# Expert weights loaded in pieces within the last batch, table and first rows ahead, and two loops written out: attention with a routed MLP on one core

## The chip, the cores and the metric

The kernel runs on 1 core of a Trainium2 chip. The metric is the time on the device in microseconds, as the median of several runs. The profile is one execution, taken by the hardware profiler; its times are counted from the start of its span.

## The reference

The input x is 16 sequences of 512 tokens with 256 channels (8192 tokens). Each row is layer-normalised to xn. One branch is self-attention with 16 heads of 16 channels, a clipped relative position bias (129 distances), softmax and an output projection. The other is a routed MLP with 16 experts of width 128, two a token, and a shared one:

```python
xn = _layernorm(x, axis=-1)
s = attention(xn)                      # scores + relative bias, softmax, values, out_w
router_logits = sigmoid(xn @ gate_w + gate_b)
values, indices = top_k(router_logits, k=2); values /= sum(values)
expert = lambda e: (silu(xn @ wg[e]) * (xn @ wu[e])) @ wd[e]
g = silu(xn + shared(xn) + values[0] * expert(indices[0]) + values[1] * expert(indices[1]))
x = x + s * g
```

All of it is float32.

## The kernel before

The program has four stages, and each engine has its own list of instructions; they meet through semaphores that an instruction raises and another engine waits for.

The first stage normalises, computes the router and ranks the tokens by expert. Every token takes two slots of a table; a table of 144 blocks of 128 slots results, every block with one expert.

The second stage is attention. `bodies` (L299) runs over 16 batches of four quarters (four heads each, a `Step`); all of it is written out. In a step TensorE does 16 score units (`scores_T`, the last matmul in L751), the row maxima for the next quarter, and the bias terms for the one after that. Its inputs lie in the big SBUF buffer `arena`: `win` holds one window of bias rows per quarter, 4 x 4096 floats a partition. The maxima go by way of POOL: ScalarE casts them (L1129, `mrow`), POOL issues four small DMAs (L630, L634) and TensorE's next step waits for these. POOL also scatters the token numbers into the table in DRAM (`scatter`, L612 to 623: three copies, two indirect DMAs a tile; two buffers, so every tile waits for the landing of the one before the last) and stores the attention rows (`store_attention`, L642). In the last batch SP loads no further operands after its second quarter. After the last step come two more: they finish the last weighing of values and project the last batch's output (L850, L859).

The third stage is the expert MLP over 144 blocks. SP loads the weights of 16 experts and the shared one (`wgu`, gate and up side by side; `wdn`) with 51 DMAs of 128 KB into `arena`, over the windows, so it first waits for the last score and the last maximum (L521, L522). POOL reads the table (`order`, L678), then gathers 128 rows a block by an indirect DMA into one of four buffers `xs` (L689); a buffer is free when TensorE has turned its rows. A block on TensorE, `mlp_block` (L975), is: gate and up of block n (L951, 4 matmuls), turn the rows of block n + 2 (L943, 2), turn the hidden rows of block n - 1 (L957, 1), down of block n - 2 (L962, 2). The weights are addressed by a register that `expert` (L966) loads from the table `block_e`. ScalarE copies the turned rows (L1140), applies silu (L1145) and copies the turned hidden rows (L1150); VectorE multiplies (L1492) and copies the result (L1497); SP stores it (L551). Every 8 blocks SP also loads 512 KB of x into `kept`.

`mlp_block` on TensorE runs in rounds of 8 slots; registers don't outlive a round:

```python
if slot == 0:
    of_block[0] = expert(n)
...
hidden(n, u, of_block[slot])
if slot < 2 and not (isinstance(n, int) and n < 2):
    of_block[slot - 2] = expert(n - 2)
if slot < ROUND - 1:
    of_block[slot + 1] = expert(n + 1)
```

The fourth stage combines: for each of 64 tiles POOL gathers two expert rows a token (L703), ScalarE loads the tile's columns, TensorE computes the shared MLP (L1010 and on), VectorE sums, multiplies by the attention row (loaded by SP, L540) and adds x.

`rounds` (L318) and `pairs` (L352) emit the third and fourth stage on SP, TensorE, ScalarE and VectorE: the first and the last round are written out, and those between are one hardware loop (`Fori`), over 8 blocks on TensorE and SP, 4 on VectorE, 2 on ScalarE. POOL's lists are written out throughout.

Of the kernel before, what the change touches and what calls it, by code (L numbers as in the profile page):

```python
# [34 lines left out]
P = 128  # L35
# [4 lines left out]
NQ = HEADS // QH  # L40
FFN_I = 128
# [6 lines left out]
XS = 4  # L48
LS = 8
ZERO_RUN = 1024  # L50
PARTS_DMAS = 3 * 16
EPITCH = 256
# [3 lines left out]
def build(nc, x, wqkvT, bqk, bv, woT, bo, relT, relrep, gw, gb, swg, swu, swd, ewg, ewu, ewd, out):  # L56
# [3 lines left out]
    NT = NTOK // P  # L60
# [22 lines left out]
    with ExitStack() as ctx:  # L83
# [120 lines left out]
        at = 0  # L204
        wgu, at = carve(win_flat, at, (KT, NE + 1, 2 * FFN_I))
        wdn, at = carve(win_flat, at, (NE + 1, D))
        xs, at = carve(win_flat, at, (XS, D))
        xsT, at = carve(win_flat, at, (2, KT, P))
        egate, at = carve(win_flat, at, (2, FFN_I))
        hid, at = carve(win_flat, at, (2, FFN_I))  # L210
        hidT, at = carve(win_flat, at, (2, P))
        ysb, at = carve(win_flat, at, (XS, D))
        cy2, at = carve(win_flat, at, (XS, D))
        cout, at = carve(win_flat, at, (XS, D))
        cs, at = carve(win_flat, at, (LS, D))
# [102 lines left out]
        def rounds(eng, total, emit, size=XS):  # L318

            assert total % size == 0 and total >= size  # L320
            for u in range(size):
                emit(u, u, 0)
            if total > 2 * size:
                with eng.Fori(1, total // size - 1) as i:
                    for u in range(size):
                        emit(size * i + u, u, i)
            if total > size:
                for u in range(size):
                    emit(total - size + u, u, total // size - 1)

# [21 lines left out]
        def pairs(eng, total, emit):  # L352

            for u in range(2):
                emit(u, u, 0)
            if total > 4:
                with eng.Fori(1, total // 2 - 1) as i:
                    for u in range(2):
                        emit(2 * i + u, u, i)
            if total > 2:  # L360
                for u in range(2):
                    emit(total - 2 + u, u, total // 2 - 1)

# [58 lines left out]
        def _(sp):  # L422
# [48 lines left out]
            def emit(s):  # L471
# [28 lines left out]
                if s.p0:  # L500
                    for half in range(2):
                        hs = slice(half * HI // 2, (half + 1) * HI // 2)
                        sp.wait_ge(S("e_done"), HI * (s.G + 3) + (half + 1) * HI // 2)
                        alone(sp)

                        wait(sp, S(f"win{s.p1q}_{half}"), 48 * (s.p1b + 1) if s.p1 else 0)
                        sp.dma_start(bias_d[s.p0q % 2, hs].rearrange("h p c -> p h c")[:, :, 0:NREL],
                                     bias_sb[:, half]).then_inc(S(f"bias_out{half}"), 16)

            def rows_stored():  # L510
# [9 lines left out]

            sp.wait_ge(S("st_done"), 16 * NQ * NB)  # L521
            sp.wait_ge(S("max_done"), HI * NQ * NB)  # L522
            w = S("mlp_in")
            for e in range(NE):
                for side, src in ((0, ewg), (1, ewu)):
                    sp.dma_start(wgu[:, :, e, side * FFN_I:(side + 1) * FFN_I],
                                 src[e].rearrange("(k p) i -> p k i", p=P)).then_inc(w, 16)
                sp.dma_start(wdn[:, e], ewd[e]).then_inc(w, 16)
            for side, src in ((0, swg), (1, swu)):
                sp.dma_start(wgu[:, :, NE, side * FFN_I:(side + 1) * FFN_I],  # L530
                             src.rearrange("(k p) i -> p k i", p=P)).then_inc(w, 16)
            sp.dma_start(wdn[:, NE], swd).then_inc(w, 16)

            for k in range(2):
                sp.wait_ge(S(f"s_out{k}"), 16 * NT // 2)
            sp.wait_ge(S("exp_done"), 16 * NQ * NB)
# [4 lines left out]

            for n in range(LS):
                load_tile(n, n)

            def store_y(n, slot, i):
                u = slot % XS
                if slot == 0 and not isinstance(n, int):
                    sp.dma_start(kept[:, bass.ds(i - 1, 1)].rearrange("p b j d -> p (b j) d"), x_rows[i - 1]).then_inc(S("x_kept"), 16)
                sp.wait_ge(S("y_ev"), n + 1)
                alone(sp)  # L550
                sp.dma_start(eout_d[rows_of(n)], ysb[:, u]).then_inc(S(f"y_out{u}"), 16)  # L551

            assert NBLK // (2 * XS) - 2 == NB
            rounds(sp, NBLK, store_y, 2 * XS)

            def store_tile(n, slot, i):
                u = slot % XS
                sp.wait_ge(S("out_done"), n + 1)
                alone(sp)
                sp.dma_start(out_flat[rows_of(n)], cout[:, u]).then_inc(S(f"out{u}"), 16)  # L560
                if not isinstance(n, int) or n + LS < NT:
                    load_tile(n + LS, slot)
# [8 lines left out]
        def _(pool):  # L571
# [72 lines left out]
            def emit(s):  # L644
                if s.proj:
                    for c in range(3):
                        if c == 2 and s.p1:
                            store_maxima(s)
                        split_low(s, c)
                spread_rows(s)  # L650
                if s.oproj:
# [3 lines left out]
                if s.oproj:  # L655
                    store_attention(s, (4, 5))

            def spread_rows(s):
                if (isinstance(s.b, int) and s.b < 0) or s.after:
                    return  # L660
                if isinstance(s.b, int) and s.b == 0 and s.qd < 2:
                    return
                tiles = range(s.G - 2 + min(s.qd, 2), s.G - 1 + min(s.qd + 1, 2)) if s.last else [s.G - 2]
                for t in tiles:
# [3 lines left out]
            def scatter_ready():  # L668
                pool.wait_ge(S("routed"), 1)
                pool.wait_ge(S("order_zeroed"), 16)  # L670

            assert NT == NQ * NB
            bodies(pool, emit, {3: scatter_ready})


            for k in range(4):
                pool.wait_ge(S(f"scatter{k // 2}_{k % 2}"), 16 * NT // 2)
            pool.dma_start(order[:], order_d.rearrange("(p b) c -> p (b c)", p=P)).then_inc(S("order_in"), 16)  # L678
            pool.wait_ge(S("order_in"), 16)
            for u in range(2):  # L680
                pool.wait_ge(S(f"xn_out{u}"), 16 * NB // 2)
            pool.wait_ge(S("st_done"), 16 * NQ * NB)
            pool.wait_ge(S("max_done"), HI * NQ * NB)
            for n in range(NBLK):
                u = n % XS
                if n >= XS:
                    pool.wait_ge(S(f"xs_in{u}"), 16 * (n // XS))
                    pool.wait_ge(S("xs_turned"), n - XS + 1)
                g.indirect_dma_start(xs[:, u], None, xn_d,  # L689
                                     bass.IndirectOffsetOnAxis(ap=order[:, n:n + 1], axis=0)).then_inc(S(f"xs_in{u}"), 16)  # L690
            for u in range(XS):
# [16 lines left out]
        def _(pe):  # L708
# [259 lines left out]
            pe.wait_ge(S("mlp_in"), 16 * 3 * (NE + 1))  # L968
            pe.wait_ge(S("op_ev"), NT)
            pe.wait_ge(S("nrm_done"), NQ * NB)  # L970
# [628 lines left out]
```

## Time and profile before

| | |
|---|---|
| median of 3 runs | 2189.39 us (2186.61 to 2191.99) |
| profiled execution | 2195.46 us |
| its span | 2193.7 us |
| TensorE busy | 1850.4 us (84%) |
| VectorE busy | 1598.2 us (73%) |
| ScalarE busy | 909.2 us (41%) |
| POOL busy | 719.7 us (33%) |
| DMA | 481.72 MB, mean 220 GB/s |

Engines are PE (TensorE's matmuls), PEld (its weight loads, beside the matmuls), DVE (VectorE), ACT (ScalarE), POOL and SP; a q behind a name means the engine's sequencer or queue. Register loads, branches and semaphores don't count as busy. PEclk is the granted share of TensorE's full clock. The idle time before an instruction is put down to what ended it; "issue" means that the profile shows nothing that it waited for.

### The profile page before, as it was taken

The numbers are of one execution on the slowest core, as the hardware profiler recorded it, in microseconds if no ns is written. First come the engines' busy times: TensorE is split into PE (matmuls) and PEld (weight loads), VectorE is DVE, ScalarE is ACT, GpSimd is POOL, SyncE is SP. The second block draws the span as 40 slices with busy tenths as digits, with TensorE's granted clock in tenths as the row PEclk, the third lists the DMA queues.
The fourth block names the chain that finished last, engine by engine and source line by source line (L and its number), as shares of the span: only waits on it lengthen the run. The fifth ranks groups of instructions, "written<-read, shape, count | busy, mean of one in ns | idle before, by whom it ended". The sixth has DMA issues, their size and how long they took to land.

```text
span 2193.7 us, 46361 instructions
## 1 busy us (share of the span) xinstructions
PE 1850.4 (84%) x13796; PEld 1176.0 (54%) x13797; DVE 1598.2 (73%) x5890; ACT 909.2 (41%) x1958; POOL 719.7 (33%) x1043
## 2 busy tenths in 40 slices
PE   4517899999999999998999989899998588888765
PEld 2303555555555555555555555555555466666554
DVE  6887888788887888887788888788874233333777
ACT  2202444444444444444444444444445233333333
POOL 2201222223222233222223322222332444443776
PEclk8657999999999999999999999899999799999999
DMA  9948899888988988897898988789881655556887
GB/s 312 333 111 214 223 245 234 235 234 232 243 232 226 247 235 248 226 241 208 221 246 241 244 227 232 207 231 251 232 218 39 211 153 166 165 152 158 240 253 217
DMA packets 504263, 481.72 MB, mean 220 GB/s; under 512 B 42146, under 2 KB 473586, under 8 KB 504066
## 3 DMA queue, kind: packets, MB, share of 16 engines
q1 hardware_dynamic: 447938, 408.02, 67.7%
q0 software_dynamic: 28448, 44.76, 7.9%
q10 hardware_dynamic: 27680, 26.52, 3.9%
q8 instruction: 99, 1.62, 0.3%
q14 instruction: 98, 0.80, 0.1%
HBM read 278.64 MB, written 199.89 MB: 218 GB/s over the span
## 4 chain that ended last, share of the span: by engine, by line
PE 48%; DVE 20%; DMA 12%; issue 12%; POOL 6%; SPq 1%; ACT 1%; DVEq 0%; POOLq 0%; ACTq 0%
PE bank L775 9%; PE bank L747 7%; PE bank L801 7%; DMA kept<-mrow 7%; PE bank L951 6%; DVE dump L1379 5%; PE bank L751 4%; PE bank L962 3%; DMA arena<-expert_out,idx 3%; DVE mrest L1378 3%; PE bank L824 2%; DVE columns L1400 2%; DVE bias_sb L1391 2%; PE bank L943 2%; PE bank L750 2%
## 5 line engine op out<-in xcount | busy, mean ns | idle before, releaser
L1114 ACT ACTIVATE kept<-bank 128x512 f32<-128x512 f32 x1024 | 607.1, 597 | 809.2 <-PE bank L751 797.4
L1378 DVE TENSOR_REDUCE mrest<-bank 128x1 f32<-128x256 f32 x1024 | 431.0, 421 | 193.2 <-PE bank L775 130.7
L1379 DVE CUSTOM_DVE_ANT_0 dump<-bank,arena 128x256 bf16<-128x256 f32 x1024 | 424.8, 415 | 0.0
L775 PE MATMUL bank<-kept 96*128 96x128 bf16 (+4 forms) x3072 | 372.7, 264 | 12.5 <-DVE mwin L1379 11.8
L747 PE MATMUL bank<-ident,arena 128*128 128x128 f32 x1536 | 354.0, 285 | 0.9 <-ACT kept L1114 0.9
L1391 DVE SCALAR_TENSOR_TENSOR bias_sb<-tri,bank 128x129 f32<-128x129 f32 x1024 | 286.1, 348 | 60.1 <-PE bank L790 58.9
L603 POOL TENSOR_TENSOR parts<-columns,parts 128x512 bf16<-128x512 f32 x96 | 111.5, 1162 | 628.5 <-DVE parts L1402 628.2
L747 PEld LDWEIGHTS bank<-ident,arena 128*128 128x128 f32 x1536 | 193.5, 142 | 205.4 <-issue 110.5
L775 PEld LDWEIGHTS bank<-kept 96*128 96x128 bf16 (+1 forms) x3072 | 196.8, 102 | 180.0 <-issue 116.4
L750 PE MATMUL bank<-kept 98*128 98x64 bf16 (+3 forms) x1024 | 282.2, 276 | 0.0
L751 PE MATMUL bank<-kept 98*128 98x448 bf16 (+3 forms) x1024 | 281.8, 275 | 0.0
L801 PE MATMUL bank<-kept,vals 128*17 128x512 f32 x2048 | 277.0, 613 | 0.7 <-ACT kept L1114 0.7
L790 PE MATMUL bank<-rel_ops,kept 96*128 96x129 bf16 (+1 forms) x1088 | 131.4, 227 | 89.7 <-DVE bias_sb L1391 68.5
L747 PE MATMUL bank<-swap,arena 128*128 128x128 f32 x512 | 145.5, 284 | 54.1 <-DMA kept<-mrow 53.9
L689 POOL DMA_INDIRECT arena<-xn_rows,order x144 | 137.1, 952 | 158.3 <-PE bank L943 121.7
L1492 DVE TENSOR_TENSOR arena<-arena,bank 128x128 f32<-128x128 f32 x208 | 59.5, 286 | 151.8 <-ACT arena L1145 120.8
L951 PE MATMUL bank<-arena 128*128 x576 | 151.4, 386 | 11.5 <-issue 11.3
L630 POOL DMA_DIRECT2D kept<-mrow x128 | 68.3, 538 | 264.2 <-ACT mrow L1129 261.5
L622 POOL DMA_INDIRECT row_of_slot<-sidx x128 | 127.8, 998 | 74.4 <-POOL sidx L618 50.3
L703 POOL DMA_INDIRECT arena<-expert_out,idx x128 | 127.6, 997 | 53.6 <-issue 32.0
L790 PEld LDWEIGHTS bank<-rel_ops,kept 96*128 96x128 bf16 (+1 forms) x1088 | 70.8, 99 | 133.4 <-DVE bias_sb L1391 82.9
L1145 ACT ACTIVATE arena<-bank 128x128 f32<-128x128 f32 x208 | 57.8, 278 | 170.2 <-PE bank L951 145.4
(148 smaller groups left out, 2662.5 us busy)
## 6 DMA issues: line engine op xcount, KB each, us to landing
arena<-bias_rows SPq DMA_DIRECT2D x128, 768.0 KB, 9.1
kept<-qk_parts SPq DMA_DIRECT2D x192, 384.0 KB, 7.7
bias_rows<-bias_sb SPq DMA_DIRECT2D x128, 516.0 KB
qk_parts<-parts SPq DMA_DIRECT2D x96, 384.0 KB
qk_parts<-parts SPq DMA_DIRECT2D x96, 256.0 KB
expert_out<-arena SPq DMA_DIRECT2D x144, 128.0 KB
arena<-bias_rows SPq DMA_DIRECT2D x256, 64.0 KB, 8.8
qk_parts<-parts SPq DMA_DIRECT2D x96, 128.0 KB
```

Source lines behind the costliest of these rows:

```text
L689: g.indirect_dma_start(xs[:, u], None, xn_d, bass.IndirectOffsetOnAxis(ap=order[:, n:n + 1], axis=0)).then_inc(S(f"xs_in{u}"), 16)
L747: pe.matmul(bank[:, c0:c0 + P], rows, one, is_transpose=True, start=i == 0, stop=True, skip_group_check=i > 0)
L750: pe.matmul(bank[:, 0:split], k[:, 1, h, J0:J0 + P], q[:, 0:split], start=False, stop=True, skip_group_check=True)
L751: mm = pe.matmul(bank[:, split:L], k[:, 0, h, J0:J0 + P], q[:, split:L], start=False, stop=True, skip_group_check=True)
L775: mm = pe.matmul(bank[to, c0:c0 + m], q[:, h, rows], k[:, X, h, j0:j0 + m], start=True, stop=True)
L790: mm = pe.matmul(bank[to, c * NREL:(c + 1) * NREL], q[:, h * L + rows.start:h * L + rows.stop], rel_ops[:], start=True, stop=True)
L801: mm = pe.matmul(OT[32 * h:32 * h + HD + 1, :], vals[:, J, qd * QH + h], probs[:, J % 2, h], start=J == 0, stop=J == TB - 1)
L951: mm = pe.matmul(ps[2 + u][:, 0:2 * FFN_I], xsT[:, u, k], w, start=k == 0, stop=k == KT - 1)
L1114: a.activation(probs[:, J % 2, h], ST[un % 2][:, :], ACT.Exp).then_inc(S("exp_done"), 1)
L1378: v.tensor_reduce(mrest[:, un:un + 1], FB[un % 3][:, EPITCH:L], AX.X, ALU.max)
L1379: v.tensor_tensor_reduce(dump[:, un % 2, 0:EPITCH], FB[un % 3][:, 0:EPITCH], win[:, s.p1q, window_at(un), 0:EPITCH], 1.0, -3.4028234663852 ...
L1391: v.scalar_tensor_tensor(bias_sb[:, half, k], tri[:], e[:, 0:1], e, ALU.mult, ALU.add).then_inc(S("e_done"), 1)
```

## The change

There are three parts. The weights' buffer is laid out by expert, `xs` moves out of the windows' region, and each of the last batch's quarters (and the step behind it) loads the weights that fit into the window which the quarter before has read: experts 0 to 7 gate and up in the first free window, 8 to 15 in the second, the shared expert's and 14 down matrices in the third, the last three down matrices in the fourth. POOL finishes the scatters within the first two quarters of the last batch (three tiles each, behind the maxima), reads the table in the third and gathers the first four blocks in the fourth. SP's wait for the attention rows and its first eight tile loads move from ahead of the expert blocks to the ninth block; TensorE no longer waits for the last attention rows. And `rounds` and `pairs` become Python loops, so that the third and fourth stage are written out.

```diff
-        wgu, at = carve(win_flat, at, (KT, NE + 1, 2 * FFN_I))
+        wgu, at = carve(win_flat, at, (NE + 1, KT, 2 * FFN_I))
+        wgu_end = at
+        wgu = wgu.rearrange("p e k i -> p k e i")
         wdn, at = carve(win_flat, at, (NE + 1, D))
-        xs, at = carve(win_flat, at, (XS, D))
...
+        WINDOW = HI * EPITCH
+        assert at <= NQ * WINDOW
+        xs, at = carve(win_flat, NQ * WINDOW, (XS, D))
...
         def rounds(eng, total, emit, size=XS):
-            for u in range(size):
-                emit(u, u, 0)
-            if total > 2 * size:
-                with eng.Fori(1, total // size - 1) as i:
-                    for u in range(size):
-                        emit(size * i + u, u, i)
-            if total > size:
+            for i in range(total // size):
                 for u in range(size):
-                    emit(total - size + u, u, total // size - 1)
+                    emit(size * i + u, u, i)
...
+                if s.last and s.qd >= 1 or s.after and s.qd == 0:
+                    load_weights(s)
+
+            def load_weights(s):
+                q = s.G - 1 - NQ * (NB - 1)
+                sp.wait_ge(S("st_done"), 16 * s.G)
+                sp.wait_ge(S("max_done"), HI * s.G)
+                w = S("mlp_in")
+                def mine(end):
+                    return q * WINDOW < end <= (q + 1) * WINDOW
+                for e in range(NE + 1):
+                    if mine((e + 1) * KT * 2 * FFN_I):
+                        for side, src in ((0, swg if e == NE else ewg[e]), (1, swu if e == NE else ewu[e])):
+                            sp.dma_start(wgu[:, :, e, side * FFN_I:(side + 1) * FFN_I],
+                                         src.rearrange("(k p) i -> p k i", p=P)).then_inc(w, 16)
+                for e in range(NE + 1):
+                    if mine(wgu_end + (e + 1) * D):
+                        sp.dma_start(wdn[:, e], swd if e == NE else ewd[e]).then_inc(w, 16)
...
             def store_y(n, slot, i):
                 u = slot % XS
+                if n == LS:
+                    for k in range(2):
+                        sp.wait_ge(S(f"s_out{k}"), 16 * NT // 2)
+                    for m in range(LS):
+                        load_tile(m, m)
...
-                spread_rows(s)
+                if not s.last:
+                    spread_rows(s)
                 if s.oproj:
                     store_attention(s, (2, 3))
                 if s.p1 and not s.proj:
                     store_maxima(s)
                 if s.oproj:
                     store_attention(s, (4, 5))
...
+                if s.last:
+                    spread_rows(s)
+                if s.last and s.qd == 2:
+                    load_order()
+                if s.last and s.qd == 3:
+                    pool.wait_ge(S("order_in"), 16)
+                    for n in range(XS):
+                        gather_rows(n)
...
-                tiles = range(s.G - 2 + min(s.qd, 2), s.G - 1 + min(s.qd + 1, 2)) if s.last else [s.G - 2]
+                tiles = range(s.G - 2 + 2 * s.qd, s.G + 1 + 2 * s.qd) if s.last else [s.G - 2]
...
             pe.wait_ge(S("mlp_in"), 16 * 3 * (NE + 1))
-            pe.wait_ge(S("op_ev"), NT)
             pe.wait_ge(S("nrm_done"), NQ * NB)
```

`load_order` holds the four scatter waits and the table's DMA that stood behind the last batch; `gather_rows` holds the body of POOL's gather loop, which now runs from block 4 on.

## Rows read from the trace of the kernel before

**Rows 1.** The page: span, shares of the chain that ended last, one instruction queue.

```profile
span 2193.7 us, 46361 instructions
...
q8 instruction: 99, 1.62, 0.3%
...
PE 48%; DVE 20%; DMA 12%; issue 12%; POOL 6%; SPq 1%; ACT 1%; DVEq 0%; POOLq 0%; ACTq 0%
```

**Rows 2.** Busy time by window: two quarters, the gap, expert blocks, last gathers.

```profile
core 0: us, PE busy (x) PEld busy (x) DVE busy (x) ACT busy (x) POOL busy (x), PEclk, DMA share, GB/s
1636.49:1660.07 23.58, 22.98 (x176) 14.11 (x174) 14.14 (x58) 10.80 (x20) 6.59 (x13) 0.93 0.38 97
1660.07:1678.97 18.90, 16.86 (x152) 9.88 (x150) 12.41 (x54) 10.20 (x19) 4.87 (x12) 1.00 0.03 9
...
1702.48:1723.95 21.47, 0.01 (x2) 0.01 (x1) 0.85 (x2) 0.00 (x0) 5.53 (x7) 0.57 0.99 298
1723.95:1729.55 5.60, 5.48 (x17) 4.15 (x18) 0.29 (x1) 2.81 (x6) 2.85 (x3) 0.51 0.37 112
1729.55:2014.34 284.79, 249.83 (x1280) 192.14 (x1278) 101.43 (x285) 111.62 (x427) 130.36 (x137) 1.00 0.55 158
2020.39:2185.71 165.32, 114.67 (x562) 84.08 (x560) 117.93 (x307) 59.05 (x187) 126.62 (x128) 0.99 0.80 237
```

**Rows 3.** The chain that ended last around the gap: start, us, what.

```profile
1677.05 1.51 DMA kept<-mrow
...
1718.45 4.61 DMA arena<-in_swd
```

**Rows 4.** Timeline about the gap: start, us, engine, line, [idle before <-releaser].

```profile
1698.76 3.72 PE L859 MATMUL bank<-wo_sb,o2T 128*128 128x256 f32 x16 [0.86 <-ACT o2T L1125]
...
1708.36 1.09 POOL L642 DMA_DIRECT2D attn_out<-s_sb  x2 [5.95 <-issue]
...
1718.00 0.95 POOL L689 DMA_INDIRECT arena<-xn_rows,order  x1 [0.30 <-issue]
...
1719.08 3.66 SPq L540 DMA_DIRECT2D arena<-attn_out  x8
...
1725.49 1.28 ACT L1145 ACT_TABLE_LOAD   x1
```

**Rows 5.** DMA issues, 1600 us to the end: KB each, median us to landing.

```profile
arena<-xn_rows,order POOLq DMA_INDIRECT x144, 3.1
...
row_of_slot<-sidx POOLq DMA_INDIRECT x12, 5.3
...
order<-row_of_slot POOLq DMA_DIRECT2D x1, 72.0 KB, 4.3
```

**Rows 6.** Timeline of TensorE: its turns of hidden rows, one a block.

```profile
1744.59 0.27 PE L957 MATMUL bank<-ident,arena 128*128 128x128 f32 x1
...
1754.80 0.27 PE L957 MATMUL bank<-ident,arena 128*128 128x128 f32 x1
1758.55 0.27 PE L957 MATMUL bank<-ident,arena 128*128 128x128 f32 x1
1760.90 0.27 PE L957 MATMUL bank<-ident,arena 128*128 128x128 f32 x1
...
1988.58 0.27 PE L957 MATMUL bank<-ident,arena 128*128 128x128 f32 x1
...
1998.73 0.27 PE L957 MATMUL bank<-ident,arena 128*128 128x128 f32 x1
2001.59 0.27 PE L957 MATMUL bank<-ident,arena 128*128 128x128 f32 x1
2003.66 0.27 PE L957 MATMUL bank<-ident,arena 128*128 128x128 f32 x1
...
2014.34 0.30 PE L957 MATMUL bank<-ident,arena 128*128 128x128 f32 x1
```

**Rows 7.** Instructions of two lines: durations in ns, min/median/max.

```profile
L966 PEldq TENSOR_LOAD <-block_e x178: 296/304/761, 1723.1 to 2010.5; - x178
...
L324 PEldq COMPARE_BRANCH x22: 83/215/238, 1754.8 to 2161.8; - x22
```

## The prediction: how it was worked out before the result

> **What bounds the kernel now.** I read the page first. The span is 2193.7 us, and the chain that ended last is TensorE work for 48% of it and "issue", an engine that waits for nothing shown, for 12% [rows 1]. That is a mean over four stages, so next I cut the span at the edges that the change touches. The reader is to see in [rows 2] that from 1702.48 to 1723.95 TensorE does nothing for 21.47 us, while the DMA engines run at a share of 0.99; that the next 5.60 us run at a granted clock of 0.51 (1.2 GHz); that the expert blocks take 284.79 us at clock 1.00; and that in the two quarters before the gap the DMA share is 0.38 and 0.03. The chain of waits says what ends the gap: the last expert weight, which the queue issues at 1718.45 and which takes 4.61 us to land [rows 3]. So this gap is a transfer that starts late, not one that is slow.
>
> For the expert blocks I read when TensorE starts each block's turn of the hidden rows (line 957, one a block from the second on) [rows 6]. In a loop of eight blocks this period is (1988.58 - 1744.59) / 15 = 16.27 us. At the back edge two blocks take 3.75 and 2.35 us (1754.80 to 1758.55 to 1760.90). The last eight blocks are already written out, so the trace shows what straight-line code costs: the edge into them takes 2.86 and 2.07 us (1998.73, 2001.59, 2003.66) and the others some 1.63.
>
> **The change, part by part.** The executed run took 2195.46 us, 1.76 more than its span; the median of the runs shown is 2189.39, so 6.07 lower. The sum is made on the executed run.
>
> A. *Weights in pieces.* 51 DMAs of 128 KB go from behind the last score to the last batch: 16 in its second quarter, 16 in the third, 16 in the fourth, 3 after. SP issues a tile load in 3.66 / 8 = 0.46 us [rows 4], so 16 take 7.3 us, hidden beside quarters of 23.58 and 18.90 us and a shorter last one [rows 2]. The last three follow the last score: the chain's weight landed 4.61 us after its issue in a saturated DMA [rows 3], so they should land by about 1699. TensorE ends the output projection at 1698.76 + 3.72 = 1702.48 [rows 4], so the weights are no longer last. The table and the first four rows must not take their place on POOL: the last scatter is issued by about 1674 (E), lands 5.3 us later, the table takes 4.3, four gathers 4 x 1.25 and the last lands in 3.1 [rows 4, 5]: near 1692, 10 us early. TensorE then starts after one register load of 0.30 us [rows 7], at 1702.8 in place of 1723.95: -21.15 us (ends -19 and -21.5). If that cover were gone, each us that the table is later than 1702 is a us lost.
>
> B. *First blocks at full clock.* The granted clock was 0.57 in the gap and 0.51 in the 5.60 us behind it, 5.48 of them busy [rows 2]: about 2.7 us lost. Two things take its place. ScalarE's table load of 1.28 us [rows 4] now lies on the first block's path. The fifth gather stands behind POOL's last store of attention rows, which was issued at 1708.36 after 5.95 us idle [rows 4]; without the weights' traffic I expect some 1706, landing at 1709, 1 us after the third block asks. I take -1.5 (ends -2.7 and +1).
>
> C. *Expert blocks written out.* What is removed is the branch, the loop counters and the arithmetic on registers for wait values. What stays is in the function that the diff leaves alone: slot 0 of each eight still loads its expert number ahead of its first matmul and slots 0 and 1 load two more, at a median of 0.304 us each [rows 7]. So the edge shrinks and does not vanish. A written-out round is 2.75 + 2.07 + 6 x 1.63 = 14.6 us, the 2.86 less 0.11 of the branch's 0.215 [rows 6, 7]. First round 14.15, sixteen at 14.6, last as now 2014.34 - 2003.66 = 10.68: 258.4 + 0.6 for register loads that last up to 0.76 us, 259 in place of 284.79: -25.8 (ends -28 and -20).
>
> What the queue gains there: at the ninth block SP waits for the attention rows (long stored) and issues eight tile loads, 3.66 us now at the stage's start [rows 4], ahead of the row load and the store of block 8. Behind that store waits VectorE's result of block 12, some 6.5 us later. The loads' 1 MB and the 512 KB row load fill about that: +1 (0 to +2).
>
> D. *Last stage written out.* POOL sets its pace: 128 gathers, 126.62 of 165.32 us busy [rows 2]. Undisturbed, one follows another after 0.95 + 0.30 = 1.25 us [rows 4]: 127 x 1.255 = 159.4. Loop edges on VectorE are part of the 5.9 us above that. I take -3.5 (ends 0 and -5.9).
>
> E. *The last batch.* POOL moves six scatters into two groups of three, behind the maxima. The third of a group waits for the first to land (5.3 us [rows 5]). The second group begins with the third quarter, at 1660 [rows 2]; a scatter takes POOL some 3.5 us (three copies, two indirect issues), so 3.5 + 5.3 + 3.5 and a little for traffic end it near 1674. Behind it waits the maxima's DMA, and TensorE on that: it is on the chain at 1677.05, with 1.51 us to land [rows 3], after four POOL issues of half a us. If the weights slow that small DMA to the scatters' 5.3 us, two steps pay 3.8 each. But each quarter's 2 MB is issued in its first 8 us, and the maxima come some 15 us in. I take +0.5 (0 to +5).
>
> Here the Trainium skill speaks against the change. "DMA: Bandwidth & Descriptors", section "Issuing engines are not separate DMA queues", says that DMAs from SP, ACT and POOL run on the same 16 engines and interleave whichever engine started them. By that, the moved weights slow POOL's maxima in the last batch, which is the +5 end; the trace agrees that traffic slows landings, since the scatters' median there is 5.3 us.
>
> Sum: -21.15 - 1.5 - 25.8 + 1 - 3.5 + 0.5 = -50.45. Executed run 2145.0, median 2189.39 - 50.45 = 2139 us, 2.3% less.
>
> **The rivals.**
> 1. *The branch is the whole edge.* Then all blocks run at 1.63 us: 17 x 8 x 1.63 + 10.68 = 232.4, 26.6 us less than in C: 2112. For it: the edge's blocks are slow only there. Against: the edge that falls through to straight-line code still takes 2.86 + 2.07. The Trainium skill, "Runtime: NRT & Kernel Launch", section "Instruction fetch mechanics", says that a taken branch breaks sequential prefetch, a reason to unroll fully; by it this rival would hold, but the branch is in the trace at a median of 0.215 us, against it.
> 2. *Straight-line code gives only the branch back.* The 16 branches return 0.215 each, 3.4 us, and the last stage nothing: C and D come to -3.4 in place of -29.3, so 2165. For it: the register loads are TensorE's own and stay. Against: 16.27 against 14.6 in the same trace.
> 3. *Slower: instruction fetch.* A loop is fetched once, written-out blocks continuously. of POOL's 5.95 us idle before 1708.36, put down to issue in a saturated DMA [rows 4], half may have been a fetch: 3.0 us. The page counts 99 instruction pieces of 16 KB, nearly all before the loops, one in 17 us [rows 1]; at that rate the last two stages' 425 us need 25. At 3.0 us each on TensorE's path that is +75: 2214. It decides from 2.0 us each (50.45 / 25). Against: the last batch is straight-line code fed by the same pieces, and TensorE is busy for 22.98 of 23.58 us of a quarter there [rows 2].
>
> **How the numbers follow.** Forecast 0.76, rival 1 0.08, rival 2 0.11, rival 3 0.05. The parts' ends give -58 to -31: 2131 to 2158. Rival 1 and 3 stay outside (0.13); the upper end goes to 2166 to take in rival 2 and the lower to 2128 for a step that gains from both. This kernel's measurement can't tell less than 0.3% (6.6 us) from no change. Faster 0.95; within 0.3% 0.01; slower 0.04, nearly all of it rival 3.
>
> **What would show it.** A: no idle stretch over 3 us on TensorE after the output projection, first weights issued near 1640, the first expert row turned near 1703. B: clock 1.00 in the first blocks. C: rounds of 14.6 us with two slow blocks each; rounds of 13.0 would be rival 1, of 16 rival 2. D: gathers every 1.26 us. E: the last batch's score steps as long as before. The prediction is wrong if the table's load or the first gathers land after 1703, if written-out blocks show idle stretches that no semaphore ends, or if the maxima's DMA in the last batch lands later than 2 us.

## The result and the profile after

The changed kernel takes 2136.1 us (median of 4 runs, 2134.94 to 2138.97) against 2188.18 us before: a ratio of 0.9761, 95% interval 0.9745 to 0.9778. It is 52.1 us faster; 2139 was forecast. Its profiled execution took 2135.47 us, span 2133.7.

The page of the changed kernel, against [rows 1]: span, the instruction queue, the shares of the chain that ended last.

```profile
span 2133.7 us, 44211 instructions
...
q8 instruction: 115, 1.88, 0.4%
...
PE 51%; DVE 21%; issue 11%; DMA 9%; POOL 7%; SPq 1%; ACT 1%; POOLq 0%; DVEq 0%; ACTq 0%
```

The chain has three points less DMA and three more TensorE: the waiting has gone, the work stayed. The q8 queue fetched 115 pieces, 16 more than before.

Busy time by window of the changed kernel, in the columns of [rows 2]: two quarters of the last batch, last score to first turned row, then to the first turned hidden row, all expert blocks, 5 us behind the ninth block and the 5 us that follow, the last stage's gathers.

```profile
1618.91:1642.50 23.59, 23.02 (x176) 14.17 (x174) 14.13 (x58) 10.80 (x20) 9.24 (x20) 0.93 0.77 197
1642.50:1661.34 18.84, 16.87 (x153) 9.90 (x151) 12.41 (x54) 10.20 (x19) 9.49 (x17) 1.00 0.45 125
1675.25:1684.68 9.43, 6.36 (x37) 4.44 (x37) 1.53 (x4) 2.31 (x5) 1.11 (x2) 1.00 0.17 51
1684.68:1687.97 3.29, 2.95 (x18) 2.19 (x17) 1.13 (x3) 2.58 (x6) 0.96 (x3) 1.00 0.27 95
1687.97:1955.34 267.37, 248.84 (x1279) 199.43 (x1278) 101.30 (x285) 110.66 (x427) 133.62 (x141) 0.98 0.61 175
1715.00:1720.00 5.00, 1.02 (x6) 0.69 (x5) 0.62 (x2) 0.59 (x2) 1.85 (x2) 0.86 0.88 292
1720.00:1725.00 5.00, 5.00 (x14) 3.81 (x14) 1.14 (x3) 1.08 (x4) 0.90 (x1) 0.50 0.18 61
1960.94:2125.61 164.67, 113.45 (x564) 83.41 (x562) 117.49 (x307) 59.33 (x187) 125.97 (x128) 1.00 0.79 238
```

The gap of 21.47 us is gone, and from the last score to the first turned hidden row the clock is 1.00. The third row still holds the output projection. The blocks lost 17.42 us, the gathers 0.65. The quarters are as long as before, with a DMA share of 0.77 and 0.45 in place of 0.38 and 0.03. The sixth and seventh rows are a new hole inside the expert blocks: TensorE is busy for 1.02 of 5 us and then runs at a granted clock of 0.50, the level of 1.2 GHz.

The two profiled spans split at the same instructions (us). "Attention" runs from the first score's start to the last score's end; here the last batch is taken out and has a row of its own.

| stretch | before | after | difference |
|---|---|---|---|
| attention without the last batch | 1423.2 | 1407.5 | -15.7 |
| last batch | 78.54 | 77.69 | -0.9 |
| last score to first turned row | 31.06 | 9.43 | -21.6 |
| to the first turned hidden row | 5.60 | 3.29 | -2.3 |
| expert blocks | 284.79 | 267.37 | -17.4 |
| to the first last-stage gather | 6.05 | 5.60 | -0.5 |
| gathers | 165.32 | 164.67 | -0.7 |
| all else | 199.2 | 198.1 | -1.0 |

The rows add up to 60.0 us, more than the 52.1 of the medians, as the profiled execution of before lay above its median.

Timelines of the changed kernel (start, us, engine, line, [idle before <-releaser]): first about the old gap, all engines.

```profile
1660.01 0.59 POOL L671 DMA_DIRECT2D order<-row_of_slot  x1
...
1666.82 0.95 POOL L678 DMA_INDIRECT arena<-xn_rows,order  x1 [0.30 <-issue]
...
1681.12 3.72 PE L871 MATMUL bank<-wo_sb,o2T 128*128 128x256 f32 x16 [0.86 <-ACT o2T L1136]
...
1684.68 0.60 PE L955 MATMUL bank<-ident,arena 128*128 128x128 f32 x4
...
1687.61 0.54 POOL L643 DMA_DIRECT2D attn_out<-s_sb  x1 [0.65 <-DVE s_sb L1494]
...
1688.45 1.00 POOL L678 DMA_INDIRECT arena<-xn_rows,order  x1 [0.30 <-PE bank L955]
...
1691.28 0.69 PE L955 MATMUL bank<-ident,arena 128*128 128x128 f32 x2 [2.17 <-DMA arena<-xn_rows,order]
...
1692.83 1.91 PE L963 MATMUL bank<-arena 128*128 x4
```

Then SP's own queue, from the last weight to the store of the ninth block.

```profile
1676.12 0.43 SPq L522 DMA_DIRECT2D arena<-in_swd  x1
1693.67 13.81 SPq L552 DMA_DIRECT2D expert_out<-arena  x8
1707.58 5.29 SPq L539 DMA_DIRECT2D arena<-attn_out  x8
1712.92 0.43 SPq L549 DMA_DIRECT2D kept<-in_x  x1
1713.46 13.99 SPq L552 DMA_DIRECT2D expert_out<-arena  x8
```

Then VectorE's copies of results at the same place, and TensorE's turns of hidden rows (L969, which was L957), to be held against [rows 6].

```profile
1714.32 0.29 DVE L1503 TENSOR_TENSOR arena<-arena,bank 128x128 f32<-128x128 f32 x1 [0.75 <-PE bank L969]
1719.22 0.42 DVE L1508 COPY arena<-bank 128x256 f32<-128x256 f32 x1 [4.62 <-DMA expert_out<-arena]
```

```profile
1714.03 0.27 PE L969 MATMUL bank<-ident,arena 128*128 128x128 f32 x1
1719.79 0.45 PE L969 MATMUL bank<-ident,arena 128*128 128x128 f32 x1 [3.98 <-DVE arena L1508]
1723.14 0.42 PE L969 MATMUL bank<-ident,arena 128*128 128x128 f32 x1
...
1750.33 0.27 PE L969 MATMUL bank<-ident,arena 128*128 128x128 f32 x1
1752.90 0.27 PE L969 MATMUL bank<-ident,arena 128*128 128x128 f32 x1
1754.96 0.27 PE L969 MATMUL bank<-ident,arena 128*128 128x128 f32 x1
```

In the first of the four, TensorE turns the first row as the output projection ends (1681.12 + 3.72 = 1684.84), where it had waited 21 us for a weight. The new wait is the fifth gather: POOL issues it at 1688.45 behind its last store, the rows are there at 1691.28, and the four matmuls of L963 that follow take 1.91 us in place of 1.03. In SP's queue the store of block 8 stands behind eight tile loads and a row load of 512 KB. VectorE has nothing to do from 1714.61 (1714.32 + 0.29) until that store has landed and freed its buffer at 1719.22, so TensorE's next turn comes after 5.76 us and not 1.63. The last three lines are the edge of a written-out round, the two blocks where one round of eight passes into the next: 2.57 and 2.06 us.

### The profile page after: what moved, and what is told of

It is laid out like the page before. It is cut to its first block, busy times and chain, and to the rows that moved or that the text cites. A ratio compares the mean times of both kernels' runs of the same rounds, so it can differ in the third digit from the quotient of the medians.

```text
span 2133.7 us, 44211 instructions
## 1 busy us (share of the span) xinstructions
PE 1839.7 (86%) x13796; PEld 1178.8 (55%) x13796; DVE 1597.2 (75%) x5890; ACT 908.2 (43%) x1958; POOL 718.8 (34%) x1043
## 4 chain that ended last, share of the span: by engine, by line
PE 51%; DVE 21%; issue 11%; DMA 9%; POOL 7%; SPq 1%; ACT 1%; POOLq 0%; DVEq 0%; ACTq 0%
PE bank L787 9%; PE bank L813 8%; PE bank L759 7%; PE bank L963 6%; DVE dump L1390 5%; DMA kept<-mrow 5%; PE bank L763 4%; POOL arena L715 3%; PE bank L974 3%; DVE mrest L1389 3%; DVE bias_sb L1402 3%; DVE columns L1411 3%; PE bank L845 2%; PE bank L762 2%; PE bank L836 2%
## 5 line engine op out<-in xcount | busy, mean ns | idle before, releaser
L787 PE MATMUL bank<-kept 96*128 96x128 bf16 (+4 forms) x3072 | 371.0, 263 | 12.7 <-DVE mwin L1390 11.8
L759 PE MATMUL bank<-swap,arena 128*128 128x128 f32 x512 | 144.6, 283 | 43.4 <-DMA kept<-mrow 42.3
L963 PE MATMUL bank<-arena 128*128 x576 | 151.9, 387 | 1.3 <-issue 0.6
L715 POOL DMA_INDIRECT arena<-expert_out,idx x128 | 126.9, 992 | 53.2 <-issue 34.7
L836 PE MATMUL bank<-columns,wqkv_sb 128*128 128x512 f32 x256 | 124.6, 610 | 0.6 <-DMA columns<-xn_cols 0.6
```

The lines of the kernel that those rows point to most:

```text
L715: g.indirect_dma_start(dst[:, u], None, eout_d, bass.IndirectOffsetOnAxis(ap=idx[:, k, n:n + 1], axis=0)).then_inc(S(f"gather{u}_{k}"), 16)
L759: pe.matmul(bank[:, c0:c0 + P], rows, one, is_transpose=True, start=i == 0, stop=True, skip_group_check=i > 0)
L787: mm = pe.matmul(bank[to, c0:c0 + m], q[:, h, rows], k[:, X, h, j0:j0 + m], start=True, stop=True)
L963: mm = pe.matmul(ps[2 + u][:, 0:2 * FFN_I], xsT[:, u, k], w, start=k == 0, stop=k == KT - 1)
```

## Experiments

Where a ratio stands, it is to the kernel before, run beside it, with its 95% interval. "Blocks" is the stretch between the first and the last turn of hidden rows, "gap" that from the last score to the first turned row, as in the table above.

**The kernel before, once more**, for the scatter of stretches that nothing changes.

> The kernel before, unchanged. The changed kernel's profile shows attention, whose instructions were not touched, 16 us shorter than the profile of before (from the first score to the last one: 1485.2 us against 1501.7). Theory (chance of one execution): attention of the same program differs by some 10 us from execution to execution, so this profile falls anywhere between 1485 and 1502 us, and the ratio is 1.000 within 0.002. Rival (the change shortens attention): this profile is at 1500 us or above again.

Ratio 1.0004 [0.9982, 1.0027]. Gap 31.29, blocks 283.11, gathers 163.60, attention without the last batch 1422.2. So a stretch comes again within 1.7 us, and attention within 1.0; in these two profiles of one program nothing like the 15.7 us there appears.

**The loops alone written out**: the kernel before with

```diff
-            for u in range(size): ...  with eng.Fori(1, total // size - 1) as i: ...
+            for i in range(total // size):
                 for u in range(size):
                     emit(size * i + u, u, i)
```

and the same in `pairs`.

> Only the two stages written out; the weights are loaded behind the last score and the tile loads ahead of the blocks, as before. Theory (the register loads of slot 0 and 1 stay, the branch and the arithmetic on registers go): rounds of 14.5 us in place of 16.27, expert blocks some 258 us in place of 284.8, last gathers 165 us as before: 26 to 28 us less in all. Rival 2 of the prediction (only the branch comes back): 3 to 4 us less. For attention: if writing out the late stages shortens it, 1485 us here.

Ratio 0.9839 [0.9808, 0.9871], 33.1 us by the medians, 27.7 by the spans of this profile and the previous run's (2190.3 and 2162.6). The blocks take 257.89 us, rounds of 14.56 on average (the third to the 17th), with 2.5 and 2.07 us at the edge. The term of 259 is confirmed with nothing else in its way, and rival 2 (16 us a round) falls. The gap stayed at 30.43.

**The weights in pieces alone**: the changed kernel with the hardware loops back, and the waits and the eight tile loads ahead of the first store.

```diff
+            for k in range(2):
+                sp.wait_ge(S(f"s_out{k}"), 16 * NT // 2)
+            for m in range(LS):
+                load_tile(m, m)
             def store_y(n, slot, i):
                 u = slot % XS
-                if n == LS: ...
```

> Only the weights in pieces, the table and the first rows ahead; the two stages stay loops, and the tile loads stand ahead of the first block's store. Theory (the gap is all that this part can take): from the last score to the first turned row 9.4 us in place of 31.1, the first blocks at full clock give 2 and lose 3 on the fifth gather: 19 to 23 us less. Rival (weights crowd the last batch): the last batch's four quarters are longer than 78.5 us by 3 or more. For attention: if this part shortens it, 1485 us here.

Ratio 0.9872 [0.9846, 0.9898], 26.7 us by the medians, 20.9 by the spans (2190.3 and 2169.4). The gap is 9.43 us, as in the changed kernel, so the loops have no part in it. The last batch takes 74.64 us: the scatters, table and weights that moved there do not lengthen it. The blocks, still looped, take 289.22: the first round is 19.1 us where the kernel before, looped as well, had 15.04, and TensorE's first wait there is again the fifth gather (2.25 us). The two parts add up to 59.8 us by their medians and to 48.6 by the spans, on either side of the 52.1 of the whole, so these runs can't tell whether the parts add up.

**The last stage looped again**, all else as changed (`rounds` with `Fori` in the four calls with `NT`, `LS`).

> The changed kernel with the last stage (tiles) as loops again, the expert blocks written out. Theory (POOL's own gathers set that stage's pace, 0.99 us each and 0.3 between them, whether the other engines loop or not): the last gathers take 165 us as in both kernels, and the time is that of the changed kernel within 2 us, ratio 0.975 to 0.978. Rival, the prediction's part D (loop edges on VectorE hold POOL back): 3 to 6 us more than the changed kernel.

Ratio 0.9767 [0.9725, 0.9808], and the gathers take 166.26 us against 164.67 written out. Two groups of rows, one of each program, POOL's gathers with what its idle time ended on: the changed kernel, then this one.

```profile
L715 POOL DMA_INDIRECT arena<-expert_out,idx x128: 949/954/1219, 1960.9 to 2125.6; - x128
its engine sat idle before it (us, times) until:
  issue: 34.7, 114
...
  DVE o2T L1549: 4.0, 13
```

```profile
L728 POOL DMA_INDIRECT arena<-expert_out,idx x128: 949/955/1218, 1972.6 to 2138.8; - x128
its engine sat idle before it (us, times) until:
  issue: 31.7, 104
...
  DVE o2T L1562: 7.0, 23
```

125.97 us busy, 34.7 between two issues and 4.0 on VectorE make 164.67 us. The gaps come to 34.7 + 4.0 = 38.7 us written out, 31.7 + 7.0 = 38.7 looped, and 165.32 - 126.62 = 38.7 before [rows 2]: a wait on VectorE only takes the place of a gap that POOL makes anyway. What differs is how long POOL's own instructions took, 1.6 us in all and within the scatter of the stretch.

**The tile loads spread**, one every eight blocks in place of eight at the ninth.

```diff
                 if n == LS:
                     for k in range(2):
                         sp.wait_ge(S(f"s_out{k}"), 16 * NT // 2)
-                    for m in range(LS):
-                        load_tile(m, m)
+                if slot == 4 and 1 <= i <= LS:
+                    load_tile(i - 1, i - 1)
```

> The changed kernel with the eight tile loads one to a round of eight blocks (in the middle of it) in place of eight in a row at the ninth block. In the changed kernel's trace VectorE waits 4.62 us there for the store of block 8, and that round of TensorE takes 20.0 us against 14.5 for the others. Theory (the store stands behind the loads in the queue): no such wait, that round 14.5, expert blocks 267 - 5.5 = 261 to 262 us; against the changed kernel 5 to 6 us less. Rival (the first 512 KB row load alone holds the store back): 1 us less or nothing.

Ratio 0.9734 [0.971, 0.9758]. The second round takes 14.53 us, the changed kernel's 20.0, and 19.12 in its second profile (below); VectorE's longest wait ahead of a copy there is 0.79 us. So the hole at the ninth block is the eight loads ahead of the store, 4.6 to 5.5 us with what follows it. The blocks take 259.60 us, as the stall at the start was also shorter in this profile (first round 16.41 us, not 17.92). That is not the edit's doing: the second profile of the changed kernel has 16.29.

**Expert numbers kept over the edge.** Written out, a register can outlive its round, so the loads at slots 0 and 1 go.

```diff
-                if slot == 0:
-                    of_block[0] = expert(n)
+                if n == 0:
+                    of_block[0] = expert(0)
...
-                hidden(n, u, of_block[slot])
+                hidden(n, u, of_block[n])
-                if slot < 2 and not (isinstance(n, int) and n < 2):
-                    of_block[slot - 2] = expert(n - 2)
-                if slot < ROUND - 1:
-                    of_block[slot + 1] = expert(n + 1)
+                if n + 1 < NBLK:
+                    of_block[n + 1] = expert(n + 1)
...
-                    down(n - 2, u, of_block[slot - 2])
+                    down(n - 2, u, of_block.pop(n - 2))
```

> The changed kernel with each block's expert number loaded once, a block ahead, and kept in its register until the block's down matmul: 34 register loads fewer (144 in place of 178), none at a round's edge ahead of the first matmul. Theory (the edge of 2.5 + 2.06 us that stays in written-out code is these register loads): both blocks at 1.63, 17 x 1.33 = 22 to 23 us less than the changed kernel, expert blocks 244 to 246 us. Rival (the edge is fetch or another engine): rounds stay at 14.5 us, no gain.

Ratio 0.9678 [0.9647, 0.971]. TensorE's turns of hidden rows in this kernel, over more than a round:

```profile
1741.03 0.27 PE L969 MATMUL bank<-ident,arena 128*128 128x128 f32 x1
1742.65 0.27 PE L969 MATMUL bank<-ident,arena 128*128 128x128 f32 x1
...
1754.03 0.27 PE L969 MATMUL bank<-ident,arena 128*128 128x128 f32 x1
1755.65 0.27 PE L969 MATMUL bank<-ident,arena 128*128 128x128 f32 x1
```

1741.03 to 1754.03 is a round of eight blocks, 13.0 us or 1.63 a block: no edge is left. Branches were gone in the changed kernel already, so what was left of the edge there (2.57 + 2.06 against 2 x 1.63, 1.4 us a round) is the reloading of registers ahead of the first matmul. The register loads themselves, in the changed kernel and in this one:

```profile
L978 PEldq TENSOR_LOAD <-block_e x178: 294/302/747, 1683.7 to 1951.4; - x178
```

```profile
L978 PEldq TENSOR_LOAD <-block_e x144: 297/475/739, 1691.8 to 1940.1; - x144
```

34 are gone. The others take a median of 0.475 us each and cost nothing, as they are issued a block ahead. The blocks take 247.76 us where 244 to 246 was expected. TensorE's turns of gathered rows now wait 15.1 us in 22 places for the gathers, where the changed kernel has 6.7 us in 8, which may be the difference; the hole at the ninth block is still there (6.53 and 3.28 us).

**The fifth and sixth gather ahead of the last stores** on POOL:

```diff
+                if s.oproj and s.after:
+                    for n in range(XS, XS + 2):
+                        gather_rows(n)
                 if s.oproj:
                     store_attention(s, (4, 5))
...
-            for n in range(XS, NBLK):
+            for n in range(XS + 2, NBLK):
```

> The changed kernel with the fifth and sixth gather issued ahead of POOL's last two stores of attention rows. In the changed kernel TensorE waits 2.17 us for the fifth gather and the next blocks run at half clock; its first two periods are 3.79 and 3.06 us. Theory (POOL's order holds that gather back): periods near 1.63, expert blocks 3 to 4 us shorter. Rival (the gather is held back by the landing, whoever comes first): under 1 us.

Ratio 0.9757 [0.9734, 0.9781]: the time can't be told from the changed kernel's. The blocks take 263.64 us, 3.7 less than in the changed kernel's first profile and 1.5 less than in its second. The fifth gather on POOL and TensorE's turns of rows in this kernel:

```profile
1694.55 1.00 POOL L681 DMA_INDIRECT arena<-xn_rows,order  x1 [1.10 <-PE bank L958]
...
1697.67 0.20 PEld L958 LDWEIGHTS bank<-ident,arena 128*128 128x128 f32 x2 [0.27 <-DMA arena<-xn_rows,order]
...
1699.67 0.44 PE L958 MATMUL bank<-ident,arena 128*128 128x128 f32 x2 [0.16 <-DMA arena<-xn_rows,order]
```

Waits of 0.27 and 0.16 us stand where 2.17 stood, and the first two periods are 1.36 and 2.01 us in place of 3.79 and 3.06. So POOL's order was the wait. What the wait cost on top differs: in the second profile of the changed kernel the matmuls behind it ran at full speed, and the first two periods were 3.60 and 1.62 us.

```profile
1692.91 0.44 PE L955 MATMUL bank<-ident,arena 128*128 128x128 f32 x2 [2.19 <-DMA arena<-xn_rows,order]
...
1693.73 1.03 PE L963 MATMUL bank<-arena 128*128 x4
```

**All three together**: tile loads spread, registers kept, gathers ahead.

> The three together on the changed kernel. Theory (three separate places on one path): 267.4 - 22.5 - 5.5 - 3.5 = 236 us for the expert blocks, 31 us less than the changed kernel, ratio to the kernel before 0.961 to 0.965. Rival (a next limit stands close behind: POOL's gathers, stores behind the row load, a block at 1.63 us by TensorE alone is not reached): 245 us or more.

2112.53 us, ratio 0.9633 [0.9606, 0.9659]: the best version, by the two ratios to the kernel before some 28 us below the changed kernel. The blocks take 239.92 us where 236 was expected: 13 of the 16 rounds behind the first take 13.0 to 13.3 us, but two late ones 14.56 and 14.93, and the last seven periods 12.06 in place of 10.79. How long TensorE's turns of gathered rows waited for the gathers (us, times), in the changed kernel and then in this one:

```profile
  DMA arena<-xn_rows,order: 6.7, 8
```

```profile
  DMA arena<-xn_rows,order: 12.7, 22
```

The gathers' DMA is now waited for in 22 places, 12.7 us. Some of that is a weight load waiting beside a matmul: TensorE is busy for 232.28 of the 239.92 us, so all the waits that are left in this stage can't be worth more than 7.6 us together.

**Attention.** The 15.7 us there belong to instructions that the change leaves alone. First the changed kernel again.

> The changed kernel, unchanged, for its attention stage. In its first profile that took 1485.2 us from the first score to the last; in five other programs with the expert blocks written out 1491 to 1499, in the kernel before 1501.7 twice. Theory (chance of one execution on top of some 6 us that every program with written-out blocks has): 1490 to 1499 us here, and some 52 us under the kernel before. Rival (it belongs to this program): 1485 us again.

Ratio 0.9786 [0.9755, 0.9817], 46.7 us by the medians. The stretches come again: blocks 265.17 us (267.37 in the first profile), attention without the last batch 1409.5 (1407.5). So it is not the chance of one execution.

Whether it belongs to the program is not shown. Ahead of the last batch all the programs so far have the same instructions and declare the same DRAM buffers. What differs is where code and buffers lie, and the chip: on record, the first four experiments ran on chip 3 and this one and the others on chip 7; the chip of the first two profiles isn't on record. On chip 3 this stretch took 1420.6 to 1422.2 us in four programs, on chip 7 1409.5 to 1418.0 in five, and the kernel before, as it stands, has no profile there.

Two more runs, on chip 7, move buffers in DRAM and change nothing else of the kernel before:

```diff
-    parts_d = dram("qk_parts", [NB, 3, KT, GROUPS * HD, 8, L], BF16)
+    parts_d = dram("qk_parts", [NB + 1, 3, KT, GROUPS * HD, 8, L], BF16)
```

> The kernel before with one DRAM buffer (the parts of queries and keys) a batch larger, unused, so that the buffers behind it lie 4.7 MB further on. In the four programs with loops in the blocks the landing of the last of a step's maxima DMAs, in the batches' first quarters, is near 4.0 us, in the written-out ones near 3.5. Theory (where the buffers lie in DRAM decides that): nearer 3.5 here, attention some 1494 us. Rival: 4.0 as in the kernel before, attention near 1500.

and, in place of that, `xn_cols` with `NT + 5` rows of which the first `NT` are used.

> The kernel before with another DRAM buffer (the normalised columns) five tiles larger, unused, so that the buffers behind it lie 0.6 MB further on. Theory and rival as for the other moved buffer: 3.5 us or 4.0 us for the landing, 1494 or 1500 us for attention.

One run each, 2180.63 and 2183.0 us beside a median of 2190.97 (seven runs, 2185.83 to 2197.74). Attention without the last batch is 1413.5 and 1414.6 us: 8.6 to 9.7 less than the 1423.2 of before, but within what the five programs with unmoved buffers took on this chip. The tile `mrow` (the row maxima on their way to TensorE) in the kernel before, then with `parts_d` larger: who waited for it, and its DMAs' landing.

```profile
  PE bank L747: 53.9, 43
...
DMA to landing us min/median/max: 1.5/2.4/7.8
```

```profile
  PE bank L747: 41.7, 34
...
DMA to landing us min/median/max: 1.5/2.3/5.2
```

TensorE waits 12.2 us less for the maxima, and the slowest of those small DMAs land sooner; with `xn_cols` it is 41.1 us, in the changed kernel 42.3. But the five programs with unmoved buffers on chip 7 wait 42.9 to 44.4 us, and the four on chip 3 48.1 to 51.9. So waits as short as these were there on chip 7 without any moved buffer, and that a buffer's place moves attention is not shown. The cause of the 15.7 us stays open; a profile of the kernel before on chip 7 would tell the chip from the program.

## Why the prediction was right, and where its steps were not

The time came out 3 us from the forecast. The two large terms, A and the loop edge of C, are shown by runs of their own; that the total came so close is partly luck. In the stretches that the change touches the profiles give -43.3 us where the sum had -50.5, and attention gave 15.7 that no step had. The medians differ by 52.1, which leaves some 9 us for attention and all else; where they come from is open.

- **A held.** -21.6 us, forecast -21.15 (-19 to -21.5). The table was read at 1660.01, the first row gathered at 1666.82, the last weight issued at 1676.12, all ahead of the output projection's end at 1684.84. In the run with the tile loads spread the gap was 11.12 us: the output projection itself took 5.09 us there, not 3.72.
- **B was mis-sized.** The clock's part was -2.3 us and the sum named the fifth gather as "1 us after the third block asks". TensorE waited 2.17 us for it and then took 1.91 us for matmuls of 1.03: the first two periods are 3.79 and 3.06 us, 3.6 above two of 1.63. So in this profile the step is worth +1.3 us and not -1.5, a little beyond its upper end. In the second profile the wait was 2.19 us, the matmuls stayed at 1.03 and the two periods were 2.0 above: -0.3, inside the range. ScalarE's table load lies ahead of the first silu (1.28 us from 1685.76), but TensorE was busy for 2.95 of the 3.29 us to the first turned hidden row.
- **C, the edge held.** Rounds of 14.58 us in the changed kernel (14.6 forecast), blocks of 257.89 with the loops alone (259). The reason given, that the register loads stay, holds as well: without them the edge is gone. Rival 1, the branch as the whole edge, falls with that. "Runtime: NRT & Kernel Launch" of the Trainium skill, section "Instruction fetch mechanics", has a taken branch break the sequential prefetch, with a stall where the target isn't loaded yet; by that the edge would go with the loop. The traces agree for about half of it only: of the 2.8 us that the edge's two blocks cost (3.75 + 2.35 - 2 x 1.63), 1.4 went with the loop and 1.4 with the registers.
- **C, the tile loads were mis-sized.** The step that failed is "the loads' 1 MB and the 512 KB row load fill about that: +1". SP took 5.29 us to issue the eight loads (3.66 before, in the old place), and the store behind them was issued at 1713.46 and landed near 1719.2, 5.7 us later, in a DMA at a share of 0.88. From the first load's issue that is 11.6 us where the step had room for 6.5. TensorE's turn came 4.1 us late (5.76 - 1.63) and the next two were slow at half clock: 5.4 us in the round (20.0 against 14.58), and spreading the loads gave 5.5 back. In the second profile the round took 19.12, 4.5 more than the others there.
- **D was wrong.** "Loop edges on VectorE are part of the 5.9 us" failed: -0.65 us in place of -3.5. The excess over one gather each 1.255 us lies in POOL's own instructions, 0.984 us on average (125.97 / 128) where I took one of 0.95. [Rows 2] had it: 126.62 us for 128 is 0.989 each, and with gaps of 0.30 that fills the stretch.
- **E held.** -0.9 us, forecast +0.5; the lower end was 0, but the last batch of one program differed by as much (78.54 and 79.41). From 1600 us on a DMA of maxima lands in 1.7 or 1.6 us (medians of 6 each, from the profile's DMA issues), where before it took 1.7 or 1.9 (8 each), and the scatters in 3.7, where they took 5.3, beside shares of 0.77 and 0.45. The order given holds, with other times: in the quarter that began at 1618.91 the weights were issued up to 1632.41, 13.5 us in and not 8, and the maxima from 1638.80, 20 us in and not 15. "DMA: Bandwidth & Descriptors" of the Trainium skill, section "Issuing engines are not separate DMA queues", has the weights and these DMAs share 16 engines, by which the maxima would land later. No later landing shows in this trace, and the last batch is no longer.
- **Rival 3 fell.** q8 fetched 16 pieces more, and no round of the written-out blocks is longer than 15.7 us in the run that has the loops alone.
- **The base.** The profiled execution of before lay 6 to 7 us above its median, that of after at its median. Shifting the sum from one to the other assumed that both programs scatter alike.

## What to carry to other kernels

When a wait is taken from a stage's start, follow what was moved behind it to the place where it lands: eight loads that were free in one place cost some 5 us in another, because a store that frees a buffer stood behind them in the same queue. When a loop is written out, look at what the loop's body did only because it was a loop: here reloading registers cost 1.4 us a round, and that took an edit of its own. Before a gain is booked on the consumer of a stage, work out the producer's mean, not median, instruction: if its sum already fills the stage, there is nothing to gain. And compare a stretch only between profiles of one chip: a difference that looks like the program's may be the chip's.

## What was not expected of the hardware

- Attention without its last batch, with the same instructions and DRAM buffers, took 1420.6 to 1422.2 us in four programs on one chip and 1409.5 to 1418.0 in five on another. Whether that is the chip or the place of code and buffers is open; either can look like a gain of a change that leaves the stage alone.
- Behind 5 us in which TensorE was busy for 1.02, it ran 5 us at a granted clock of 0.50, so this hole cost more than its length: 5.4 us where the turn came 4.1 late. That price isn't fixed. In the second profile of the same kernel it was 4.5 us for a turn 4.4 late, and behind a wait of 2.2 us at the stage's start the four matmuls took 1.91 us in one profile and 1.03 in the other.
- A register load on TensorE took a median of 0.302 us in the changed kernel and 0.475 where the blocks ran without a pause, at no cost to the path.
